# Masks of four self-attentions: an identity pass on TensorE against an add on VectorE

## Chip, cores and metric

One core of a Trainium2 chip. The metric is the device time of one launch in microseconds (us), median of three runs; "profiled execution" means the one execution whose trace is read here.

## What is computed

A Perceiver-like network of four layers over x of shape (8, 64, 512), which is 512 tokens of width 512, with a context of (8, 1024, 128). Each layer adds, one after the other, a cross-attention (x0 to x3), a self-attention (a0 to a3) and a feed-forward block (f0 to f3), each on the layer-normed x. The four self-attentions have 16 heads and head width 128; a0, a1 and a3 add a 64-wide rotary part to the scores, a2 has none and shares keys and values among four heads. Cut to what matters here (a3; a0, a1 and a2 are the same without the causal mask):

```
scores = jnp.einsum('bqhd,bkhd->bhqk', qf, k) * scale
scores = jnp.where(causal[None, None], scores, jnp.float32(-1e+30))
attn = jax.nn.softmax(scores, axis=-1)
o = jnp.einsum('bhqk,bkhd->bqhd', attn, v).reshape(b, s, H * VD)
```

A batch element has only 64 tokens, and the kernel computes the scores in tiles of 128 tokens, two batch elements at a time. So in all stages a mask is needed that keeps the two elements of a tile apart: 0 inside an element, -1e30 outside it ("full"), and in a3 also -1e30 above the diagonal ("causal").

## The kernel before, in words

All engines run their own hand-written program; the stages follow each other in one order, x0, a0, f0, x1 and so on, and named semaphores tie the engines together. Nothing is scheduled by a planner: the order on each engine is the order of the calls in its functions.

Tokens stand in four tiles of 128 (TT = 4). A head's scores are a PSUM bank of 128 x 512 float32: four 128 x 128 blocks side by side, one for each token tile, where query tile t meets key tile t alone.

**a0, a1, a3** (`roped`). TensorE goes through, for each head h: the keys of h (`key`), in most heads one rotary projection for a pair of later heads (`rope`, L805, 12 matmuls, or 3 for a0's keys), the transposes of the probabilities of head h-1 (`turn`, L1169), the values of h (`value`, L1162), the mix of h-1 (`mix`, L1178), the scores of h (`scores`, L1189 to L1194), the output projection of h-1 (`out`, L1207, 12 matmuls) and the query of h+1 (`query`, L805; 12 matmuls, 3 in a1). The last heads (14 and 15, and `out` of 15) have no rotary projection, and after the scores of head 15 only `out(14)` is left to do before `turn(15)`. The scores of a head are opened by one bfloat16 matmul that writes the mask into the whole bank, and the eight float32 matmuls are added onto it:

```
pe.matmul(bank[2].rearrange("p (t k) -> p t k", t=TT), identb[:, :], mask, start=True, stop=False)
```

VectorE goes through, for each head h: `normalise(h-1)` (L2721 sum, L2722 reciprocal, L2723 multiply), a piece of weight work for a later stage (`aside`, a1: L2648, a3: L2654 to L2656), the rotary products of the projection (`rope`, L2598, four to six instructions), `mixed(h-1)` (L2644, the low part of the head's output, for which the last four matmuls of `out(h-1)` wait) and `shift(h)` (L2714 row maximum of the bank, L2715 bank minus maximum into SBUF). ScalarE then takes the exponential (L1948), `normalise(h)` follows, and `turn(h)` on TensorE waits for it (semaphore "normed"). GpSimd adds the two rotary products (L3172, or L3175 and L3176) once VectorE's rope is done, and makes the low parts of the weights (L3126): "wo" for `out`, "wq" for the next query.

**a2** (`grouped`). TensorE: `turn(h-1)` (L1419), `scores(h)` (mask L1408, then four matmuls L1411), `mix(h-1)` (L1428), `query(h+1)` (L805, 12), `out(h-1)` (L1441, 12). VectorE: `shift(h)`, `mixed(h-1)` (L2774), `normalise(h)`. GpSimd: "wo" (L3126), one block of an int8 weight (L3247, L3248), "wq" (L3126). The exponential is L2119.

x2, the cross-attention with a causal mask, opens its scores in the same way (L1289), with an own function.

The step `shift` before:

```
then(dve.tensor_reduce(most, masked, AX.X, ALU.max))
dve.tensor_tensor(to, masked, spread(most.unsqueeze(2), [P, TT, P]), ALU.subtract
```

`then` puts a semaphore step behind an instruction and lets VectorE wait for it before it goes on. `maskb` is a bfloat16 copy of the two masks made once; the float32 masks are in `const`, read by `cst("full")` and `cst("causal")`.

## Time and profile before

| | us |
|---|---|
| median of 3 runs | 2475.92 (2474.38 to 2476.49) |
| profiled execution, its own time | 2475.22 |
| its span in the trace | 2473.4 |
| TensorE busy (matmuls) | 2367.2, 96% of the span |
| VectorE busy | 1530.7, 62% |
| ScalarE busy | 1165.6, 47% |
| GpSimd busy | 1080.5, 44% |

Start and end of the self-attention stages lie near 402 and 616 us (a0), 1210 and 1417 us (a1), 1604 and 1764 us (a2), 2201 and 2418 us (a3). The page's chain of work that ended last gives TensorE 56%, VectorE 23%, "issue" 9%, ScalarE 7% and GpSimd 5%. In the rows, PE is TensorE's matmul queue, PEld its weight loads, DVE VectorE, ACT ScalarE, POOL GpSimd. A matmul's own duration includes its way through the array, so what one costs the queue is read from the distance between starts.

### The profile page before, as it was taken

What the parts mean: (1) busy time and instruction counts of PE and PEld (TensorE: products, weight loads), DVE (VectorE), ACT (ScalarE), POOL (GpSimd) and SP (SyncE); (2) the same over time, 40 slices, a digit from 0 to 9 for tenths busy, and PEclk for the clock granted to TensorE, in tenths of its full rate; (3) what the DMA queues carried; (4) which work ended last, traced back from release to release, by engine and by line L of the source; (5) the groups of instructions that cost most, each with busy time, mean ns of one, the idle gap of its engine ahead of it and who ended that gap; (6) DMA issues with size and microseconds to landing.
All of it is one profiled execution on the core that took longest, in us unless ns stands there. A gap on an engine that the chain in (4) does not pass through costs nothing.

```text
span 2473.4 us, 36664 instructions
## 1 busy us (share of the span) xinstructions
PE 2367.2 (96%) x13799; PEld 1985.4 (80%) x13799; DVE 1530.7 (62%) x2538; ACT 1165.6 (47%) x2182; POOL 1080.5 (44%) x857
## 2 busy tenths in 40 slices
PE   9999999999998999999999999899889999999997
PEld 7899977887786769998788877788668999878884
DVE  6677745654225767775487765524754777457776
ACT  3566732443332346665344356434344666533433
POOL 2455522543444765553255306957211555324440
PEclk9999999999999999999999999999999999999999
DMA  8422221221333222213643253222133221423320
GB/s 284 157 92 93 77 86 38 66 63 39 90 97 135 94 79 69 72 66 137 205 136 107 88 168 113 71 89 89 38 150 108 70 83 53 155 86 105 97 84 18
DMA packets 87985, 244.09 MB, mean 99 GB/s; under 512 B 8867, under 2 KB 26275, under 8 KB 79504
## 3 DMA queue, kind: packets, MB, share of 16 engines
q1 hardware_dynamic: 75520, 186.82, 22.5%
q0 software_dynamic: 12304, 55.08, 6.6%
q8 instruction: 106, 1.74, 0.3%
q14 instruction: 55, 0.45, 0.1%
HBM read 211.43 MB, written 22.05 MB: 94 GB/s over the span
## 4 chain that ended last, share of the span: by engine, by line
PE 56%; DVE 23%; issue 9%; ACT 7%; POOL 5%; DMA 1%; ACTq 0%; SPq 0%; POOLq 0%; DVEq 0%
PE banks L805 12%; DVE arena L2437 9%; PE bank L805 8%; PE bank L1026 5%; PE banks L1484 5%; DVE arena_r L2544 5%; PE bank L1207 5%; ACT arena_r L1689 3%; PE bank L1509 3%; POOL arena L3226 2%; PE banks L1178 2%; ACT arena L1707 2%; PE banks L1022 2%; PE bank L1441 2%; PE banks L1193 2%
## 5 line engine op out<-in xcount | busy, mean ns | idle before, releaser
L3062 POOL TENSOR_TENSOR arena<-arena 128x1024 f32<-128x1024 f32 x192 | 364.2, 1897 | 420.8 <-DVE arena L2441 420.8
L805 PE MATMUL bank<-arena_r 128*128 128x256 f32 (+1 forms) x2747 | 444.5, 308 | 2.9 <-ACT arena_r L1689 2.6
L805 PEld LDWEIGHTS bank<-arena_r 128*128 128x128 f32 x2747 | 368.6, 189 | 23.5 <-issue 4.0
L1689 ACT ACTIVATE arena_r<-bank 128x512 fp32r<-128x512 f32 x448 | 264.0, 594 | 223.8 <-PE bank L988 169.6
L2544 DVE TENSOR_TENSOR arena_r<-bank,arena_r 128x512 fp32r<-128x512 f32 x384 | 263.4, 686 | 38.5 <-ACT arena_r L1689 37.8
L805 PE MATMUL banks<-arena_r,kv_r 128*128 128x512 f32 x768 | 256.1, 414 | 1.3 <-DVE arena L2497 1.3
L1707 ACT ACTIVATE arena<-banks,arena 128x1024 f32<-128x1024 f32 x192 | 214.4, 1117 | 76.9 <-DVE arena L2437 75.7
L1689 ACT ACTIVATE arena<-banks 128x512 f32<-128x512 f32 (+2 forms) x242 | 144.5, 601 | 215.5 <-PE banks L805 72.4
L2437 DVE TENSOR_REDUCE arena<-banks 128x1 f32<-128x1024 f32 x192 | 234.6, 1222 | 2.7 <-PE banks L805 1.0
L988 PE MATMUL bank<-const,arena 128*128 128x128 f32 x1536 | 229.6, 272 | 5.1 <-DVE kvT_r L2432 2.4
L805 PE MATMUL banks<-arena_r 128*128 128x512 f32 (+1 forms) x901 | 225.0, 393 | 7.9 <-DVE arena_r L2520 2.6
L988 PEld LDWEIGHTS bank<-const,arena 128*128 128x128 f32 x1536 | 182.6, 140 | 33.5 <-issue 5.5
L805 PEld LDWEIGHTS banks<-arena_r 128*128 128x128 f32 x901 | 167.3, 190 | 44.1 <-DVE arena_r L2520 3.2
L2598 DVE TENSOR_TENSOR arena<-banks,const 32x512 f32<-32x512 f32 (+2 forms) x212 | 145.7, 687 | 83.9 <-PE banks L805 79.2
L805 PE MATMUL banks<-arena_r,kvT_r 128*128 128x512 f32 x504 | 182.4, 396 | 0.6 <-POOL kvT_r L3126 0.6
L1689 ACT ACTIVATE arena_r<-banks 128x512 fp32r<-128x512 f32 x144 | 82.5, 597 | 164.7 <-PE banks L787 82.5
L1207 PE MATMUL bank<-arena_r 128*128 128x512 f32 x576 | 149.4, 409 | 4.8 <-DVE arena_r L2644 2.7
L805 PEld LDWEIGHTS banks<-arena_r,kv_r 128*128 128x128 f32 x768 | 130.5, 189 | 19.0 <-DVE arena L2497 2.1
L3126 POOL TENSOR_TENSOR arena_r<-wo,arena_r 128x512 fp32r<-128x512 f32 x48 | 74.1, 1543 | 136.6 <-ACT arena_r L1689 136.6
L1207 PEld LDWEIGHTS bank<-arena_r 128*128 128x128 f32 x576 | 107.3, 194 | 28.1 <-DVE arena_r L2644 4.2
L1026 PE MATMUL bank<-arena_r,kv_r 128*128 128x512 f32 x384 | 122.4, 436 | 0.0
L2441 DVE RECIPROCAL arena<-arena 128x1 f32<-128x1 f32 x192 | 31.5, 164 | 132.5 <-ACT arena L1707 132.5
(337 smaller groups left out, 4513.8 us busy)
## 6 DMA issues: line engine op xcount, KB each, us to landing
arena_r<-kvx SPq DMA_DIRECT2D x32, 1024.0 KB, 5.0
kvx<-arena_r SPq DMA_DIRECT2D x8, 2048.0 KB, 6.3
wo<-in_o_a SPq DMA_DIRECT2D x64, 256.0 KB, 2.6
wq_pair<-in_o_x SPq DMA_DIRECT2D x48, 320.0 KB, 4.2
wq<-in_q_a SPq DMA_DIRECT2D x48, 256.0 KB, 2.7
wq_pair<-in_q_x SPq DMA_DIRECT2D x16, 704.0 KB, 4.0
wq_pair<-in_q_x SPq DMA_DIRECT2D x8, 1216.0 KB, 6.4
arena<-in_q_x SPq DMA_DIRECT2D x8, 1216.0 KB, 5.2
```

Of the source, the lines that this page charges most:

```text
L805: m = pe.matmul(out, w, a, start=start and n == 0, stop=stop and n == len(parts) - 1)
L988: m = pe.transpose(out[:, j * P:(j + 1) * P], probs[n % 4][:, (4 * half + j) * P:(4 * half + j + 1) * P], ident)
L1026: return pe.matmul(acc[t][:, :], a[:, t, h // 2, :, :, h % 2].rearrange("p b s -> p (b s)"), w[h % 4], start=start, stop=stop)
L1207: m = pe.matmul(acc[t], parts[n][0][:, t * P:(t + 1) * P], parts[n][1], start=h == n == 0, stop=last and n == 2)
L1484: m = pe.matmul(bank[b][:, :], w[:, k * P:(k + 1) * P], x_part[:, k, :], start=n == k == 0, stop=n == len(terms) - 1 and k == KT - 1)
L1509: m = pe.matmul(acc[t][:, :], h_part[:, t * P:(t + 1) * P], w, start=False, stop=closing)
L1689: act.activation(out, in_, ACT.Copy).then_inc(sem(name), 1)
L1707: act.activation(probs[n % 4], two_banks(n % 2), ACT.Exp, bias=xneg[n % 4], accum_out=xsum[n % 4]).then_inc(sem("exp_done_x"), 1)
L2437: dve.tensor_reduce(xneg[n % 4], two_banks(n % 2), AX.XY, ALU.max, negate=True).then_inc(sem("xmax_done"), 1)
L2544: dve.tensor_tensor(pT_lo[g % 2][to], bank[4 + u % 2][:, :].rearrange("p (j c) -> p j c", j=4), pT_hi[g % 2][to].bitcast(F32), ALU.subtrac ...
L2598: return dve.tensor_tensor(out[to, :].rearrange("p (b s) -> p b s", b=B), product[rows, :].rearrange("p (b s) -> p b s", b=B), spread(tabl ...
L3062: pool.tensor_tensor(probs[n % 4], probs[n % 4], xinv[n % 4].broadcast_to([P, LK]), ALU.mult).then_inc(sem("normed_x"), 1)
```

## The change

The mask pass is taken out of `scores` in a0, a1, a3 and a2, and the first block's first matmul opens the bank in its place. `shift` gets one instruction more: it first adds the float32 mask to the bank and writes the sum to SBUF, then takes the maximum of that and subtracts it in place. x2 keeps its pass.

```diff
@@ roped, scores(h) on TensorE
-                    pe.matmul(bank[2].rearrange("p (t k) -> p t k", t=TT), identb[:, :], mask, start=True, stop=False)
                     for t in range(TT):
                         at_t = slice(t * P, (t + 1) * P)
-                        pe.matmul(bank[2][:, at_t], qn[:, at_t], kn[:, at_t], start=False, stop=False)
+                        pe.matmul(bank[2][:, at_t], qn[:, at_t], kn[:, at_t], start=t == 0, stop=False)
                         m = pe.matmul(bank[2][:, at_t], qr[:, at_t], kr[:, at_t], start=False, stop=t == TT - 1)
@@ grouped, scores(h) on TensorE
-                    pe.matmul(bank[1].rearrange("p (t k) -> p t k", t=TT), identb[:, :], mask, start=True, stop=False)
                     for t in range(TT):
                         at_t = slice(t * P, (t + 1) * P)
-                        m = pe.matmul(bank[1][:, at_t], gqn[0][:, at_t], gkn[h // G][:, at_t], start=False, stop=t == TT - 1)
+                        m = pe.matmul(bank[1][:, at_t], gqn[0][:, at_t], gkn[h // G][:, at_t], start=t == 0, stop=t == TT - 1)
@@ VectorE
-                    shift(h0, h, 2, sm)
+                    shift(h0, h, 2, sm, ATTN[st]["mask"])
...
-            def shift(h0, h, b, to):
+            def shift(h0, h, b, to, name):
+
                 n = h0 + h + 1
                 dve.wait_ge(sem("s_ready"), n)
-                masked, most = bank[b].rearrange("p (t k) -> p t k", t=TT), (smax, smax2)[h % 2]
-                then(dve.tensor_reduce(most, masked, AX.X, ALU.max))
-                dve.tensor_tensor(to, masked, spread(most.unsqueeze(2), [P, TT, P]), ALU.subtract
+                scores, most = bank[b].rearrange("p (t k) -> p t k", t=TT), (smax, smax2)[h % 2]
+                then(dve.tensor_tensor(to, scores, spread(cst(name)[:, None, :], [P, TT, P]), ALU.add))
+                then(dve.tensor_reduce(most, to, AX.X, ALU.max))
+                dve.tensor_tensor(to, to, spread(most.unsqueeze(2), [P, TT, P]), ALU.subtract
                                   ).then_inc(sem("shifted"), 1)
...
-                    shift(h0, h, 1, gpr[0])
+                    shift(h0, h, 1, gpr[0], "full")
```

## Rows read from the trace of the kernel before

**Rows 1.** The page's busy time by engine.
```profile
PE 2367.2 (96%) x13799; PEld 1985.4 (80%) x13799; DVE 1530.7 (62%) x2538; ACT 1165.6 (47%) x2182; POOL 1080.5 (44%) x857
```
**Rows 2.** One line's instructions, L1189: durations in ns, min/median/max.
```profile
L1189 PE MATMUL banks<-maskb,identb x48: 376/379/390, 421.7 to 2402.7; 128*128 128x512 bf16 x48
```
**Rows 3.** Timeline, weight loads, scores of a0's head 13: start us, us, what.
```profile
578.82 0.10 PEld L1189 LDWEIGHTS banks<-maskb,identb 128*128 128x128 bf16 x1
...
579.26 0.30 PEld L1193 LDWEIGHTS banks<-arena 128*128 128x128 f32 x2
579.48 0.30 PEld L1192 LDWEIGHTS banks<-arena 128*128 128x128 f32 x2
```
**Rows 4.** Lines of VectorE: durations in ns, and who waited for L2723 (us, times).
```profile
L2721 DVE TENSOR_REDUCE soft<-arena x64: 674/686/690, 426.0 to 2407.0; 128x4 f32<-128x512 f32 x64
...
L2598 DVE TENSOR_TENSOR arena<-banks,const x212: 670/691/697, 408.9 to 2381.9; 32x512 f32<-32x512 f32 x76, 64x512 f32<-64x512 f32 x22, 128x512 f32<-128x512 f32 x8
...
L2723 DVE TENSOR_TENSOR arena<-arena,soft x64: 691/692/1546, 427.0 to 2408.0; 128x512 f32<-128x512 f32 x64
...
  PEld banks L1169: 7.7, 7
```
**Rows 5.** Timeline, a0's last head.
```profile
606.38 0.69 DVE L2723 TENSOR_TENSOR arena<-arena,soft 128x512 f32<-128x512 f32 x1
606.87 1.35 POOL L3126 TENSOR_TENSOR arena_r<-wo,arena_r 128x512 fp32r<-128x512 f32 x1 [9.56 <-ACT arena_r L1689]
607.13 0.42 PEld L1169 LDWEIGHTS banks<-const,arena 128*128 128x128 f32 x4 [1.49 <-DVE arena L2723]
```
**Rows 6.** Timeline, a1's head 1.
```profile
1258.95 1.31 POOL L3126 TENSOR_TENSOR arena_r<-wo,arena_r 128x512 fp32r<-128x512 f32 x1 [0.61 <-ACT arena_r L1689]
...
1259.26 1.55 DVE L2723 TENSOR_TENSOR arena<-arena,soft 128x512 f32<-128x512 f32 x1
...
1261.27 0.59 PEld L1169 LDWEIGHTS banks<-const,arena 128*128 128x128 f32 x4
```
**Rows 7.** Timeline, a3's head 7, a head whose shift follows a rope of VectorE.
```profile
2309.76 0.68 DVE L2714 TENSOR_REDUCE soft<-banks 128x4 f32<-128x512 f32 x1
...
2310.57 1.29 POOL L3176 TENSOR_TENSOR arena<-arena 64x512 f32<-64x512 f32 x1
...
2312.79 0.69 DVE L2723 TENSOR_TENSOR arena<-arena,soft 128x512 f32<-128x512 f32 x1
...
2314.99 0.58 PEld L1169 LDWEIGHTS banks<-const,arena 128*128 128x128 f32 x4
```
**Rows 8.** Timeline, a1's head 14.
```profile
1400.61 0.69 DVE L2723 TENSOR_TENSOR arena<-arena,soft 128x512 f32<-128x512 f32 x1
...
1401.35 0.50 PEld L1169 LDWEIGHTS banks<-const,arena 128*128 128x128 f32 x4
```
**Rows 9.** Timeline, a2: head 7, then the last head.
```profile
1688.46 1.30 POOL L3247 TENSOR_TENSOR wq_pair<-wq_pair,arena 128x512 f32<-128x512 f32 x1
...
1690.34 0.69 DVE L2723 TENSOR_TENSOR arena<-arena,soft 128x512 f32<-128x512 f32 x1
...
1693.13 0.59 PEld L1419 LDWEIGHTS banks<-const,arena 128*128 128x128 f32 x4
...
1753.99 0.69 DVE L2723 TENSOR_TENSOR arena<-arena,soft 128x512 f32<-128x512 f32 x1
...
1755.05 0.59 PEld L1419 LDWEIGHTS banks<-const,arena 128*128 128x128 f32 x4
```
**Rows 10.** Timeline, a3's first heads: the last four matmuls of out(0).
```profile
2235.63 0.77 PEld L1207 LDWEIGHTS bank<-arena_r 128*128 128x128 f32 x4 [3.13 <-DVE arena_r L2644]
```
**Rows 11.** Stretch of a0's end with its granted clock; out(15) of a0, then of a1.
```profile
608.40:612.00 3.60, 2.84 (x10) 2.32 (x11) 0.69 (x1) 0.62 (x2) 0.00 (x0) 0.52 0.00 0
...
611.22 4.93 PE L1207 MATMUL bank<-arena_r 128*128 128x512 f32 x12 [0.69 <-ACT arena_r L1689]
...
1413.42 3.29 PE L1207 MATMUL bank<-arena_r 128*128 128x512 f32 x12 [0.69 <-ACT arena_r L1689]
```

More of the change, by code:

```diff
@@ L1090, in roped @@
                 pre = PRE[st]
-                mask = maskb[:, int(ATTN[st]["mask"] == "causal"), None, :].broadcast_to([P, TT, P])
                 def from_tokens(b, hi, lo, first=None):
@@ L1366, in grouped @@
                     "heads", "q", "kv", "kready", "split", "wsplit", "chunks"))
-                mask = maskb[:, 0, None, :].broadcast_to([P, TT, P])
                 def from_tokens(b, hi, lo, first=None):
```

## The prediction

> **What bounds the kernel now.** I read the page's busy table first: TensorE works 96% of the span, VectorE 62% [rows 1]. Then the timeline of one head in the middle of each of the four stages, to see whether TensorE ever waits there: it doesn't, its weight loads follow each other without a hole, so one head's time is the sum of TensorE's instructions. Then the lines by source, to see where TensorE does wait for the softmax chain: the turn of a head (L1169) waited for VectorE's L2723 only 7 times in 48 heads, 7.7 us together [rows 4]. Last, at each of the 64 heads, the distance between the end of L2723 and the turn's first load, which I call the cover; where the turn is waiting it is 0.05 us. The kernel is bound by TensorE in the bodies of the stages and by the chain scores, shift, exponential, normalise, turn at their ends. The change takes from the first and gives to the second, so both must be counted.
>
> **What it removes.** One bfloat16 matmul of 512 columns in each of 64 heads (48 in the three roped stages, 16 in a2) [rows 2]. Its 379 ns are the time through the array; its price is the distance between starts. From the mask's load to the second pair of score loads 0.44 us pass, from that pair to the next 0.22 (578.82, 579.26, 579.48) [rows 3]; without the mask both would be 0.22. So 0.22 us a head, 64 x 0.22 = **14.1 us** off TensorE's queue.
>
> **What it adds.** One VectorE tensor_tensor per head that reads PSUM and a constant. The nearest row is the rotary product from a bank and a constant, 691 ns; with 0.03 for the semaphore step I take 0.72 us. The maximum now reads SBUF, as L2721 does (686 ns), and the subtraction two SBUF tiles, as L2723 (692); from a bank and an SBUF tile L2598 takes 691, so the source makes no difference and these two cost what they did [rows 4]. 64 x 0.72 = 46 us more of VectorE work, at 62% busy, matters only in the chain to the turn.
>
> The Trainium skill ("VectorE: DVE Perf Modes", the section on the TRN2 errata) gives VectorE a shorter fixed term for an SBUF source than for a PSUM one, 58 against 120 cycles. That would be about 0.06 us back on each of the two, an estimate from that page, some 1.3 us over ten exposed heads; 692 from SBUF beside 691 from PSUM shows none of it, and the sum leaves it out.
>
> **A second cost, contention.** The subtraction changes its form. As L2723's form it reads two SBUF tiles, and this form shows what happens beside a GpSimd add: in a1's head 1 GpSimd began at 1258.95 and ended at 1260.26, L2723 came at 1259.26 and took 1.55 us, to 1260.81, that is to 0.55 after GpSimd's end; its median is 0.69 [rows 4, 6]. L2598, which reads one SBUF tile, never took over 697 ns in 212 [rows 4]. So the new add and maximum are safe, the new subtraction and the old L2723 are not, and the question is what GpSimd does when they come.
> - *Heads with a rope before the shift.* GpSimd's L3175 and L3176 start when VectorE's rope ends. In a3's head 7 the last ends at 2311.86; the new subtraction would come at 2309.76 + 1.44 = 2311.20, so it ends at 2311.86 + 0.55 = 2312.41 instead of 2311.16: 1.25 us, not 0.72. Cover: 2314.99 - 2313.48 = 1.51, less 0.05, less 0.22 as TensorE comes sooner while the rope sets VectorE's time: 1.24 [rows 7]. Just even; six such heads in a3 and one in a0: 0.1 us. In the others of a0 and a1 the cover is about 2.2.
> - *Heads without a rope.* The subtraction meets nothing, but L2723 moves. Before, it came 0.49 us before GpSimd's "wo" (606.38, 606.87) [rows 5]; 0.72 later in the chain it comes 0.23 behind it, waits as in [rows 6], and ends 0.55 after GpSimd: 606.65 + 1.29 + 0.55 = 608.49 instead of 607.07. Against TensorE, which is 0.22 ahead, that is 1.63 us. Mid-stage covers, read in the same way at every head, are 2.0 to 4.8 and hold it.
>
> **Where there is no cover**, every microsecond of the chain is paid:
> - the first head of each stage, where ScalarE's order ties GpSimd to the exponential so that nothing new collides: 4 x 0.72 = 2.9. In a3 head 1 TensorE also waits for VectorE's queue (3.13 us before out(0)'s last four, because normalise, aside and rope stand before L2644) [rows 10]; the shift's delay goes straight into it and takes head 1's 0.22: 0.2;
> - the last head of a0, a1 and a3 and a1's head 14 (its turn at 1401.35 is 0.05 behind L2723's end) [rows 5, 8]: 4 x 1.63 = 6.5;
> - a1's head 13, after a rope and one of the 7 that wait already [rows 4]: 1.25 + 0.22 = 1.5;
> - a1's head 1: end 1260.81, turn 1261.27, so 0.41 of cover [rows 6] against 1.27 + 0.22: 1.1;
> - a2's last head: cover 1755.05 - 1754.68 = 0.37, less 0.05, against 0.72: 0.4. Its other heads have 1693.13 - 1691.03 = 2.10 [rows 9] against 0.72 plus one wait of about 0.5 at the subtraction: nothing.
>
> Sum of losses 2.9 + 0.2 + 6.5 + 1.5 + 1.1 + 0.4 = 12.6, with the 0.1 for the heads just even 12.7. Net 12.7 - 14.1 = **-1.4 us**. On the profiled execution, 2475.22 (a span of 2473.4 and 1.8 around it), that gives 2473.8; on the median, 0.7 higher, **2474.5 us**.
>
> Bounds of what the trace doesn't show: the add costs from 0.67 to 0.70 us before its semaphore step (least and most of L2598's 212) [rows 4], 0.3 us over the eleven exposed places. The wait at a collision lies between 0 and 0.86 (L2723's median against its 1546 ns); over the six exposed places that hold it, 0 gives 4.9 us less loss (rival 1), and the upper end is what I took, since [rows 6] is the same pair of instructions in the same order.
>
> **Rivals.**
> 1. *No collisions.* The new order leaves VectorE ahead of GpSimd, or the in-place subtraction isn't held: all exposed places pay 0.72, or 0.94 after a rope. Loss 2.9 + 0.2 + 4 x 0.72 + 0.94 + 0.53 + 0.4 = 7.8, net -6.3, 2469.6 us. For it: L2723 now mostly comes first, and 0.23 us decides. Against it: every time GpSimd was 0.2 us or more ahead, L2723 was longer [rows 6]. Chance 0.25. The Trainium skill ("SBUF — State Buffer", Who interferes with whom) calls the port shared by the two engines an exclusive lock for whoever starts first, for VectorE instructions with two SBUF inputs; by it the collisions are there and the sum stands.
> 2. *TensorE's clock falls in more stage ends.* At a0's end the granted clock was 0.52, near the 1.2 GHz level, after the waits around the last turn, and out(15) took 4.93 us; in a1, after waits as long, it stayed at 1.00 and took 3.29 [rows 11]. With 1.4 us more idle, a1 and a2 may fall too: 2 x 1.64 = 3.3 us, 2477.8 us. Chance 0.13.
> 3. *Slower: a2's heads become bound by the chain.* If the subtraction, due near 1688.4, loses to L3247, which ends at 1689.76, it ends at 1690.31 and the chain is 1.76 us late: L2723 ends at 1692.79, while the turn is due at 1693.13 - 0.22 = 1692.91 [rows 9]. That still holds. If L2723 then meets GpSimd's "wq" as well (0.86), the turn comes 0.8 us late. So it decides where both collide in one head; in 14 heads it is +11 us, 2485 us. Against it: L2723 ran undisturbed in a2's head 7. Chance 0.11.
>
> **How the numbers follow.** The forecast holds 0.51, rivals 0.25, 0.13 and 0.11. About 0.2% (4.95 us) is what a measurement of this kernel can tell from no change. Faster by more: most of rival 1 and a tail of the forecast, 0.23. Slower by more: rival 3 and a little of rival 2, 0.13. Same: 0.64. The range takes in rival 1's centre and, above, rival 2 with some of its spread, 2469.0 to 2480.0, and leaves out rival 3 and rival 1's lower half.
>
> **What would show it.** In the changed profile: L1189 and L1408 gone; the middle heads of each stage shorter by 0.22 (a2 7.96 to 7.74, a1 11.15 to 10.93); shift three instructions of about 0.69; the new subtraction with a median of 0.69 and a cluster near 1.2 after ropes; L2723 up to 1.55 in many more heads than now; the turn waiting for L2723 about 9 to 15 times, near 20 us in all, the longest (about 2.9 where 1.49 stood) in the last heads. Wrong would be: any stage whose middle heads aren't 0.22 shorter (the cover is smaller than I read), last turns waiting only 2.2 us (no collisions, 2469.6), or a clock under 1.00 at the ends of a1 or a2.

## The result and the profile after

The changed kernel takes 2484.35 us (median of 8 runs, 2478.92 to 2486.77) against 2475.76 (8 runs, 2471.03 to 2476.96) for the kernel before on the same chip: ratio 1.0036, 95% interval 1.0027 to 1.0045. That is **8.6 us slower**; the forecast was 2474.5, with a range that ended at 2480.0. The profiled execution has a span of 2485.0 us.

Busy time by engine, from the page of the changed kernel:

```profile
PE 2364.6 (95%) x13735; PEld 1977.4 (80%) x13735; DVE 1617.1 (65%) x2602; ACT 1164.1 (47%) x2182; POOL 1084.6 (44%) x857
```

In what follows an instruction of VectorE is *held* when it comes while GpSimd is working and ends later for it, which I call a collision; *rope heads* are those whose shift follows a rope (the odd heads 1 to 13 of a0, a1 and a3). The 64 passes are gone (13799 matmuls to 13735). VectorE has 64 instructions more, and 86 us more of busy time [rows 1] where 64 x 0.69 is 44: the other 42 us are instructions that ran longer. In the chain of work that ended last, TensorE's share fell from 56% to 50% and VectorE's rose from 23% to 29%.

```profile
PE 50%; DVE 29%; issue 9%; ACT 6%; POOL 5%; DMA 1%; ACTq 0%; SPq 0%; DVEq 0%; POOLq 0%
```

The lines of the softmax chain: add, maximum, subtraction, normaliser's multiply (ns, min/median/max), and who waited for the last of them (us, times):

```profile
L2711 DVE TENSOR_TENSOR arena<-banks,const x64: 678/690/694, 424.2 to 2413.8; 128x512 f32<-128x512 f32 x64
...
L2712 DVE TENSOR_REDUCE soft<-arena x64: 685/686/689, 424.9 to 2414.5; 128x4 f32<-128x512 f32 x64
...
L2713 DVE TENSOR_TENSOR arena<-arena,soft x64: 691/693/1232, 425.7 to 2415.2; 128x512 f32<-128x512 f32 x64
...
L2721 DVE TENSOR_TENSOR arena<-arena,soft x64: 691/1544/1631, 428.0 to 2417.5; 128x512 f32<-128x512 f32 x64
  PEld banks L1168: 31.5, 26
```

The add costs its 0.69 us. Maximum and subtraction cost what they did at the median (686 and 693 ns), but 21 of the 64 subtractions take about 1.2 us. The median of the multiply went from 692 to 1544 ns [rows 4], and the turn (L1168) of the three roped stages now waits for it 26 times and 31.5 us, where it waited 7 times and 7.7. (Waits are those of the turn's weight loads; the rows of the matmul queue show the same waits about 0.4 us shorter.)

It is tempting to set these 23.8 us more against the 14.1 of the pass and to be content with +9.7, close to the 8.6 measured. That would be luck: not every one of these waits costs. In a3's head 7 the turn now waits 0.92 us, but the values behind it no longer wait 0.80 us for ScalarE, as they did before. Weight loads of TensorE, before and then changed:

```profile
2314.99 0.58 PEld L1169 LDWEIGHTS banks<-const,arena 128*128 128x128 f32 x4
2316.37 0.97 PEld L1162 LDWEIGHTS banks<-wk,arena 128*128 128x128 f32 x8 [0.80 <-ACT arena L1689]
```
```profile
2326.45 0.43 PEld L1168 LDWEIGHTS banks<-const,arena 128*128 128x128 f32 x4 [0.92 <-DVE arena L2721]
2326.97 0.97 PEld L1161 LDWEIGHTS banks<-wk,arena 128*128 128x128 f32 x8
```

The six such waits of a3 (5.5 us) and the six of about 0.2 us in a0 cost nothing, as the times of the stages below show.

**One head that shows it.** Timeline of the changed kernel, a1's head 7 (start us, duration us, what):

```profile
1326.00 1.30 POOL L3174 TENSOR_TENSOR arena<-arena 64x512 f32<-64x512 f32 x1
...
1326.62 1.22 DVE L2713 TENSOR_TENSOR arena<-arena,soft 128x512 f32<-128x512 f32 x1
1327.88 0.63 ACT L1944 ACTIVATE arena<-arena 128x512 f32<-128x512 f32 x1 [5.09 <-DVE arena L2713]
1328.42 0.61 ACT L1685 ACTIVATE arena_r<-wo 128x512 fp32r<-128x512 f32 x1
...
1329.18 1.30 POOL L3124 TENSOR_TENSOR arena_r<-wo,arena_r 128x512 fp32r<-128x512 f32 x1 [1.88 <-ACT arena_r L1685]
...
1329.48 1.54 DVE L2721 TENSOR_TENSOR arena<-arena,soft 128x512 f32<-128x512 f32 x1
...
1331.08 0.42 PEld L1168 LDWEIGHTS banks<-const,arena 128*128 128x128 f32 x4 [0.69 <-DVE arena L2721]
```

Read it from above. GpSimd's rope came before the subtraction, which ends 0.54 us after it (1327.84 against 1327.30) and is 0.53 us longer. Then the exponential; behind it, in ScalarE's order, the copy of wo; behind that GpSimd's low part of wo, 0.30 us ahead of the multiply, which again ends 0.54 us after GpSimd. Two collisions in one head. The same head in the kernel before:

```profile
1324.59 0.63 ACT L1689 ACTIVATE arena_r<-wo 128x512 fp32r<-128x512 f32 x1 [0.20 <-PE bank L1207]
...
1325.35 0.69 DVE L2723 TENSOR_TENSOR arena<-arena,soft 128x512 f32<-128x512 f32 x1
1325.37 1.85 POOL L3126 TENSOR_TENSOR arena_r<-wo,arena_r 128x512 fp32r<-128x512 f32 x1 [0.94 <-ACT arena_r L1689]
```

There the copy of wo waited for TensorE (0.20 us for L1207), VectorE came first by 0.02 us, and it was GpSimd that took 1.85 us instead of 1.3. I had read the durations of VectorE and not those of GpSimd.

**By stage.** The distance between turns, read at the first weight load of each turn, tells where the time went. ("First to last turn" leaves out what stands ahead of the first turn and behind the last.) "After the last turn" runs to the next pause of TensorE of more than 1.2 us, which is the same place in every kernel here. All are us, as a difference to the kernel before; the forecast's column sums its own steps. The other columns are experiments below.

| stretch | forecast | changed | wo first | filled waits | bank operands |
|---|---|---|---|---|---|
| first turns, four stages | +2.0 | +2.2 | +2.2 | +2.2 | +2.0 |
| a0, first to last turn | -1.6 | -1.7 | -1.7 | -1.6 | -2.6 |
| a1, first turn to head 12 | -1.5 | **+0.8** | -2.3 | +0.8 | -2.4 |
| a1, head 12 to last turn | +4.1 | **+6.4** | +3.6 | +4.8 | +1.2 |
| a2, first to last turn | -2.9 | -2.3 | -2.2 | -1.8 | -2.4 |
| a3, first to last turn | -1.4 | -1.4 | -1.5 | -1.4 | -2.9 |
| after the last turn of a0 | 0 | +1.2 | 0.0 | -2.4 | -0.3 |
| after the last turn of a1 | 0 | **+3.0** | +2.0 | 0.0 | +0.3 |
| after the last turn of a3 | 0 | +1.1 | +0.9 | -1.5 | -1.5 |
| sum | -1.3 | +9.3 | +1.0 | -0.9 | -8.6 |

(First turns: the gap ahead of the turn's first load, longer by 3.1 us over the four stages in the changed kernel, less 4 x 0.22 for the pass.) The changed column differs from the difference of the two spans, 11.6, by what lies between the stages, which the change doesn't touch. Nearly all of the miss is in a1 and behind last turns.

**The clock.** Stretches of the changed kernel at a1's end (start:end, length, busy time of the engines with their counts, granted clock, DMA share, GB/s), then TensorE in the last of them:

```profile
1395.00:1400.00 5.00, 2.04 (x11) 1.84 (x11) 3.63 (x4) 3.11 (x7) 2.88 (x4) 0.84 0.18 52
1400.00:1405.00 5.00, 5.00 (x33) 4.80 (x33) 1.59 (x3) 1.19 (x2) 0.23 (x1) 0.82 0.37 121
...
1420.00:1425.00 5.00, 3.63 (x13) 2.73 (x12) 1.60 (x6) 1.19 (x2) 0.00 (x0) 0.50 0.00 0
```
```profile
1398.16 0.97 PE L1168 MATMUL banks<-const,arena 128*128 128x128 f32 x4 [2.96 <-DVE arena L2721]
1398.93 1.91 PE L1161 MATMUL banks<-wk,arena 128*128 128x128 f32 x8
...
1409.99 1.06 PE L1161 MATMUL banks<-wk,arena 128*128 128x128 f32 x8
...
1419.25 1.11 PE L1168 MATMUL banks<-const,arena 128*128 128x128 f32 x4 [2.70 <-DVE arena L2721]
1421.05 2.07 PE L1177 MATMUL banks<-arena 128*128 128x128 f32 x8 [0.69 <-ACT arena L1685]
1423.81 5.44 PE L1205 MATMUL bank<-arena_r 128*128 128x512 f32 x12 [0.69 <-ACT arena_r L1685]
```

After the wait of 2.96 us ahead of head 13's turn (3.38 at the weight loads) the granted clock fell: the same eight matmuls of L1161 took 1.91 us there and 1.06 one head later. After the last turn's wait the stretch is at 0.50, the 1.2 GHz level, and out(15) takes 5.44 us against the 3.29 of [rows 11].

### The profile page after: what moved, and what is told of

Same layout as the page of the kernel before. It is cut to its first block, busy times and chain, and to the rows that moved or that the text cites. A ratio compares the mean times of both kernels' runs of the same rounds, so it can differ in the third digit from the quotient of the medians.

```text
span 2485.0 us, 36600 instructions
## 1 busy us (share of the span) xinstructions
PE 2364.6 (95%) x13735; PEld 1977.4 (80%) x13735; DVE 1617.1 (65%) x2602; ACT 1164.1 (47%) x2182; POOL 1084.6 (44%) x857
## 4 chain that ended last, share of the span: by engine, by line
PE 50%; DVE 29%; issue 9%; ACT 6%; POOL 5%; DMA 1%; ACTq 0%; SPq 0%; DVEq 0%; POOLq 0%
PE banks L805 9%; PE bank L805 9%; DVE arena L2433 8%; PE bank L1026 5%; PE banks L1480 5%; DVE arena_r L2540 5%; DVE arena L2594 4%; PE bank L1205 3%; ACT arena_r L1685 3%; PE bank L1505 3%; POOL arena L3224 2%; PE banks L1022 2%; PE bank L1437 2%; ACT arena L1703 2%; POOL wq_pair L3221 1%
## 5 line engine op out<-in xcount | busy, mean ns | idle before, releaser
L1944 ACT ACTIVATE arena<-arena 128x512 f32<-128x512 f32 x48 | 30.3, 632 | 211.7 <-DVE arena L2713 211.7
L3124 POOL TENSOR_TENSOR arena_r<-wo,arena_r 128x512 fp32r<-128x512 f32 x48 | 62.4, 1300 | 144.4 <-ACT arena_r L1685 144.4
```

## The experiments

My theory at this point, **A**: the changed kernel pays for collisions with GpSimd at both VectorE instructions of the chain that read two SBUF tiles, for the add in the heads without cover, and for TensorE's clock in the longer waits. The rivals are named run by run. The kernel before was measured again beside every group of runs (medians 2474.99 to 2476.52), and each ratio is to the one of its own group; a difference by medians between groups carries about 1 us of that.

### 1. The gain alone

No pass and no add. This kernel leaves the masks of the four stages out of the computation.

```diff
-                then(dve.tensor_tensor(to, scores, spread(cst(name)[:, None, :], [P, TT, P]), ALU.add))
-                then(dve.tensor_reduce(most, to, AX.X, ALU.max))
-                dve.tensor_tensor(to, to, spread(most.unsqueeze(2), [P, TT, P]), ALU.subtract
+                then(dve.tensor_reduce(most, scores, AX.X, ALU.max))
+                dve.tensor_tensor(to, scores, spread(most.unsqueeze(2), [P, TT, P]), ALU.subtract
```

> The mask is left out of the four self-attentions: no TensorE pass and no add on VectorE, shift has its two old instructions. Both theories give TensorE's share alone: 64 x 0.22 = 14.1 us less than before, 2461.7 us, with every middle head 0.22 shorter and the last turns waiting as before (1.5 us). If it gives under 10 us, the pass was worth less than its distance between starts.

Measured: 2463.03 us, ratio 0.9940 (0.9923 to 0.9956), so 12.5 us off where 14.1 was forecast. The turn waited 7 times, 9.2 us. The 14.1 lies inside the interval (11 to 19 us), and the price of the pass was right or nearly so.

This run shows one thing more. With no add at all, the multiply is held in 19 of the 48 roped heads (2 in the kernel before, 45 in the changed kernel), all of them rope heads. Timeline of a1's head 7 here:

```profile
1319.22 0.63 ACT L1685 ACTIVATE arena_r<-wo 128x512 fp32r<-128x512 f32 x1
...
1319.99 1.30 POOL L3123 TENSOR_TENSOR arena_r<-wo,arena_r 128x512 fp32r<-128x512 f32 x1 [0.73 <-ACT arena_r L1685]
...
1320.19 1.66 DVE L2720 TENSOR_TENSOR arena<-arena,soft 128x512 f32<-128x512 f32 x1
```

In a rope head VectorE's rope sets the time of the chain. Without the pass TensorE, and with it wo, comes 0.22 us sooner against that chain. That is more than the 0.02 us by which VectorE had come first. Taking the pass away is enough to bring this collision. Here it mostly finds cover; in a1's head 13 the turn waits 1.81 us instead of 0.67.

### 2. The cost alone

The kernel before with its pass, and the changed kernel's three instructions in the shift: the add on top, with maximum and subtraction reading its sum.

```diff
                     pe.matmul(bank[2].rearrange("p (t k) -> p t k", t=TT), identb[:, :], mask, start=True, stop=False)
...
+                then(dve.tensor_tensor(to, scores, spread(cst(name)[:, None, :], [P, TT, P]), ALU.add))
```

> The TensorE pass stays and VectorE adds the mask as well, in the changed kernel's three instructions. Theory A (two collisions with GpSimd lengthen the chain from 3.74 to 5.4 to 5.8 us, and TensorE's clock falls in the longer waits): about 22 us of the changed kernel's losses less what 0.22 more time per head covers, so 2491 to 2497 us. Theory B (only the added 0.72 us in the chain, no collisions): 11 exposed places x 0.72 = 8 us, 2484 us.

Measured: 2492.99 us, ratio 1.0066 (1.0049 to 1.0083), +17.4 us on the before of these runs (2475.55). The interval is 12 to 20 us. The forecast's 12.7 counts TensorE 0.22 us ahead in six places; with the pass kept that falls away, which makes it about 11.4 (an estimate from the prediction's own terms). So the added VectorE work costs more than forecast, and the step that failed is on this side. Cost and gain together make +4.9 by the medians, not 8.6. Each of the two is uncertain by about 4 us, so these runs don't show that the two effects strengthen each other.

### 3. Four corners: who reads two SBUF tiles

Two edits to the changed kernel, each alone and both together. On the subtraction's side the add writes its sum back into the PSUM bank, and maximum and subtraction read it there. On the multiply's side (a0, a1, a3) the exponential writes bank 2, and the normaliser's sum and multiply read it there. No instruction is added or taken out; only which of them have two SBUF inputs differs. The subtraction's side:

```diff
-                then(dve.tensor_tensor(to, scores, spread(cst(name)[:, None, :], [P, TT, P]), ALU.add))
-                then(dve.tensor_reduce(most, to, AX.X, ALU.max))
-                dve.tensor_tensor(to, to, spread(most.unsqueeze(2), [P, TT, P]), ALU.subtract
+                then(dve.tensor_tensor(scores, scores, spread(cst(name)[:, None, :], [P, TT, P]), ALU.add))
+                then(dve.tensor_reduce(most, scores, AX.X, ALU.max))
+                dve.tensor_tensor(to, scores, spread(most.unsqueeze(2), [P, TT, P]), ALU.subtract
```

> The changed kernel, but the add writes back into the PSUM bank, and the maximum and the subtraction read the bank as they did before; the subtraction then reads one SBUF tile only. Theory A: the subtraction is 0.69 everywhere, the chain after a rope falls from 5.83 to about 5.3, a1's odd heads lose most of their wait: 3 to 5 us under the changed kernel, 2480 us. Theory B: the same as the changed kernel, 2484.

The multiply's side:

```diff
-                    act.activation(pr[:, :, :], sm[:, :, :], ACT.Exp, scale=c["scale"]).then_inc(sem("exp_done"), 1)
+                    act.activation(bank[2].rearrange("p (t k) -> p t k", t=TT), sm[:, :, :], ACT.Exp, scale=c["scale"]).then_inc(sem("exp_done"), 1)
...
-                dve.tensor_tensor(to, to, spread(sinv.unsqueeze(2), [P, TT, P]), ALU.mult).then_inc(sem("normed"), 1)
+                dve.tensor_tensor(to, exps, spread(sinv.unsqueeze(2), [P, TT, P]), ALU.mult).then_inc(sem("normed"), 1)
```

> The changed kernel with only the exponential's side on the bank: in a0, a1 and a3 the exponential writes PSUM bank 2, the normaliser's sum and multiply read it there; the add still writes SBUF and the subtraction still has two SBUF inputs. With the kernel that has only the subtraction on the bank (2480.0, 4.4 us under the changed one) and the one with both (2467.7, 16.7 under) this is the fourth corner. Theory A (the two collisions cost separately, the multiply's the more because it happens in all heads without a rope too, the last heads among them): 10 to 13 us under the changed kernel, 2471.5 to 2474.5, ratio to before 0.998 to 0.9995. Theory B (each collision covers for the other, and only both removed gain): 2477 or more.

Both sides:

> As bank_sub, and in a0, a1 and a3 the exponential is written into the bank too, so that the sum and the multiply of the normaliser read PSUM and no VectorE instruction of the chain reads two SBUF tiles. Theory A: no collision is left, the chain is 3.74 + 0.72 = 4.46 in every head, a1's heads are 0.22 shorter than before, the last turns wait about 2.2: 2469.6 us. Theory B: the same as the changed kernel, 2484.

And the multiply's side in the kernel before, with its mask pass:

> The kernel before, mask pass and all, with one thing changed: the exponential of a0, a1 and a3 writes into PSUM bank 2, and the sum and the normaliser's multiply read it there and write SBUF, so that no VectorE instruction of these chains has two SBUF inputs. It tells how much of the gain of the kernel with bank operands belongs to the change's mask add and how much the kernel before had lying there. Theory A (collisions with GpSimd were rare in the kernel before and met cover: one in a1's head 1 with 0.41 us left): within 2 us of the kernel before, 2473.5 to 2476, ratio 0.999 to 1.000; bank operands then matter only once the add has moved the chain onto GpSimd. Theory B (the bank operands are a gain by themselves, whatever the mask): 2467 to 2469, ratio 0.997.

| kernel | median us | ratio to before (95%) | chain, rope heads | chain, others |
|---|---|---|---|---|
| changed | 2484.35 | 1.0036 (1.0027, 1.0045) | 5.83 | 5.24 to 5.40 |
| subtraction from the bank | 2479.99 | 1.0017 (1.0007, 1.0027) | 5.32 | 5.25 to 5.41 |
| multiply from the bank | 2468.21 | 0.9966 (0.9952, 0.9979) | 4.95 | 4.43 |
| both | 2467.68 | 0.9962 (0.9948, 0.9975) | 4.44 | 4.45 |
| before, multiply from the bank | 2474.33 | 0.9992 (0.9981, 1.0002) | 3.70 | 3.71 |

(The chain runs from the start of shift to the end of the multiply; in the kernel before it is 3.73. All are of a0, a1 and a3. First heads, where the multiply took about 0.8 us at most, are not in "others".) In the corner with both, no instruction of these chains is held, in a2 neither. Its subtraction and multiply:

```profile
L2713 DVE TENSOR_TENSOR arena<-banks,soft x64: 691/691/693, 424.1 to 2400.6; 128x512 f32<-128x512 f32 x64
...
L2722 DVE TENSOR_TENSOR arena<-banks,soft x48: 691/691/693, 426.4 to 2402.9; 128x512 f32<-128x512 f32 x48
...
  PEld banks L1168: 14.0, 8
```

So the collisions are what made this change a loss: without them the same idea is 0.38% faster than the kernel before, and the turn waits 8 times instead of 26. They cost 16.7 us by the medians, what they do to the clock included. The multiply's side alone gave 16.1 us where 10 to 13 were expected; the subtraction's gave 4.4, inside its range. Nearly all of it hangs on the multiply: with it alone on the bank the time is that of both within the intervals, though the subtraction still reaches 1227 ns in rope heads, since a chain of 4.95 fits under the cover there and one of 5.83 doesn't in a1. In the kernel before, the same edit gives nothing that can be told from zero: the collisions came with the change. In rope heads either half of it is enough: the add with the pass kept (experiment 2, where 45 multiplies are held) or the missing pass without an add (experiment 1). In the other heads it takes the add, which moves the multiply behind GpSimd's start.

By the Trainium skill ("SBUF — State Buffer", Who interferes with whom) a VectorE instruction with two SBUF inputs contends with a GpSimd instruction that reads SBUF, because its second input comes through a read interface that the two share under an exclusive lock, and one with at most one SBUF input doesn't contend. The durations of the corners agree, form by form: 691 to 693 ns from the bank beside 1544 from SBUF.

### 4. The step that failed, by itself

In the changed kernel, ScalarE makes the copy of wo ahead of the exponential in a1's odd heads. Only ScalarE's order changes.

```diff
+                    first = st == "a1" and h >= 2 and h % 2 == 0
+                    if first:
+                        output_weights(st, h - 1)
                     if h:
                         soft(h - 1)
-                    if h >= 2:
+                    if h >= 2 and not first:
                         output_weights(st, h - 1)
```

> The changed kernel; in a1's odd heads 1 to 13 ScalarE makes its bfloat16-like high part of wo ahead of the exponential instead of behind it, nothing else. It tests the step of the prediction that failed: GpSimd's low part of wo was taken as tied to TensorE, while in the changed kernel's trace it starts 0.30 us before L2721 in these heads, because ScalarE's copy of wo stands behind the exponential. Theory A (that order makes a second collision: chain 5.83 us where one collision alone gives about 5.0): L2721 takes 0.69 again in a1's odd heads, the chain from the add to its end 4.9 to 5.1, the turn's wait of 0.69 goes, a pair of heads in a1 goes from 22.37 to about 21.7 to 21.9, and the time is 3 to 5 us under the changed kernel's 2484.3, 2479.3 to 2481.3, ratio to before 1.0015 to 1.0025. Theory B (the rope's collision at the subtraction holds the chain by itself): L2721 stays at 1.5 and the time at 2483 to 2485.

Measured: 2477.29 us, ratio 1.0005 (0.9996 to 1.0014), so 7.1 us off the changed kernel by the medians. Timeline of a1's head 7:

```profile
1321.66 1.22 DVE L2716 TENSOR_TENSOR arena<-arena,soft 128x512 f32<-128x512 f32 x1
1322.29 0.63 ACT L1685 ACTIVATE arena_r<-wo 128x512 fp32r<-128x512 f32 x1 [4.02 <-PE bank L1205]
1322.91 0.63 ACT L1944 ACTIVATE arena<-arena 128x512 f32<-128x512 f32 x1
1323.07 1.31 POOL L3127 TENSOR_TENSOR arena_r<-wo,arena_r 128x512 fp32r<-128x512 f32 x1 [0.74 <-ACT arena_r L1685]
...
1324.51 0.84 DVE L2724 TENSOR_TENSOR arena<-arena,soft 128x512 f32<-128x512 f32 x1
```

GpSimd's wo ends at 1324.38, before the multiply comes. The chain is 5.08 us instead of 5.83, and a pair of a1's heads takes 21.88 us where it took 22.38 (before: 22.31), the whole gain of two passes. The rope's collision at the subtraction is still there, so rival B falls. It gave more than the 3 to 5 us expected, and the table by stage says where: 3.1 us in the body of a1, as expected, 2.8 more between head 12 and the last turn, and 2.4 after the last turns. Head 13's turn waited 1.82 us instead of 2.96 (2.24 instead of 3.38 at the weight loads), and the clock held:

```profile
1391.01 0.65 PE L1168 MATMUL banks<-const,arena 128*128 128x128 f32 x4 [1.82 <-DVE arena L2724]
1391.50 1.06 PE L1161 MATMUL banks<-wk,arena 128*128 128x128 f32 x8
```

A single reordering in seven heads takes back most of the loss.

### 5. The clock, with a control

The changed kernel, with matmuls of unused data while TensorE waits for the turn: 20 ahead of head 15's in a0, a1 and a3, and in a1 20 ahead of head 13's and 10 ahead of head 14's.

```diff
                 def turn(h):
+                    n = {15: 20, 14: 10 * (st == "a1"), 13: 20 * (st == "a1")}.get(h, 0)
+                    if n:
+                        pe.wait_ge(sem("shifted"), h0 + h + 1)
+                        unread(2, n)
                     pe.wait_ge(sem("normed"), h0 + h + 1)
```

> The changed kernel with nothing changed but this: while TensorE waits for the turn, it runs matmuls of unused data into the bank that the turn is going to write: 20 of them ahead of the turn of head 15 in a0, a1 and a3, 20 ahead of head 13 and 10 ahead of head 14 in a1. They begin once the subtraction of that head has read its bank and should end before L2721 does; the chain to the turn gets no shorter. Theory A (besides the waits, part of the loss is TensorE's clock, which falls to the 1.2 GHz level around the long waits: matmuls of a1's heads 13 to 15, its end and a0's end run at about half speed for several us): the granted clock stays at or near 1.00 in 1395 to 1430 us, out(15) of a1 takes 3.3 us again where the changed kernel's took 5.4, and the time is 6 to 11 us under the changed kernel's 2484.3, 2473 to 2478, ratio to the kernel before 0.999 to 1.001. Theory B (the loss is the waits alone, the clock only follows them): within 1 us of the changed kernel, 2483 to 2485, or a little above it for the work added.

The same edit in the kernel before:

> The kernel before with the same unused matmuls as in the run that filled TensorE's waits in the changed kernel (20 ahead of the turn of head 15 in a0, a1 and a3, and in a1 20 ahead of head 13 and 10 ahead of head 14). The control for that run, which was 7.7 us under the changed kernel. Theory A (it is the change that lengthened the waits enough for the clock to fall in a1; before, only a0's end ran at the 1.2 GHz level, which is worth about 1.6 us, 4.93 against 3.29 of one out): 2473.5 to 2476.5, at most 2.5 us under the kernel before. Theory B (the clock cost as much before, and the filling is a gain by itself whatever the mask): 6 us or more under it, 2470 or less.

Measured: 2476.68 us with the changed kernel, ratio 0.9995 (0.9986 to 1.0004), so 7.7 us off it; 2476.52 with the kernel before, ratio 1.0005 (0.9996 to 1.0014), no gain. Stretches of a1's end in the first, and its out(15):

```profile
1395.00:1400.00 5.00, 5.00 (x41) 4.82 (x42) 2.54 (x4) 1.79 (x3) 1.16 (x3) 1.00 0.52 170
1400.00:1405.00 5.00, 4.76 (x28) 3.65 (x27) 4.20 (x6) 2.45 (x4) 1.28 (x1) 1.00 0.00 2
...
1415.00:1420.00 5.00, 3.63 (x18) 2.67 (x18) 2.97 (x8) 1.19 (x2) 0.00 (x0) 1.00 0.01 3
1420.00:1425.00 5.00, 5.00 (x43) 4.05 (x43) 4.83 (x16) 0.00 (x0) 0.00 (x0) 1.00 0.00 0
```
```profile
1417.61 3.29 PE L1209 MATMUL bank<-arena_r 128*128 128x512 f32 x12 [0.69 <-ACT arena_r L1689]
```

The clock stays at 1.00 and out(15) is 3.29 us again, with the chain of a1's head 15 as long as in the changed kernel (5.36 us). The rival, that the clock only follows the waits and costs nothing, falls. The control isn't a clean one: in the kernel before, the matmuls of unused data are longer than the waits of a1's heads 13 and 14 (0.67 and 0.13 us) and push them back, so that a1 from head 12 to the last turn takes 3.2 us longer there, while the stretches after the last turns of a0, a1 and a3 are 2.3, 1.1 and 1.4 us shorter. Its zero is a sum of the two. It shows that filling isn't a gain by itself, and not how little the clock cost before. The table by stage shows how much it did: filled, the changed kernel is 2.4 and 1.5 us *under the kernel before* behind the last turns of a0 and a3 (out(15) takes 3.28 us in both, where it took 4.93 and 5.49). These 3.9 us are clock that the kernel before had lost as well, so the 7.7 us are not all a price of the change.

### 6. Where the loss lies

The changed kernel with the pass and the old shift kept in a1 alone.

```diff
+def masked_on_pe(st, h):
+    return st == "a1"
```

> The changed kernel, but a1 alone keeps the TensorE pass and the old shift (maximum and subtraction from the bank); a0, a2 and a3 have the add on VectorE. Theory A (a1 holds the whole loss, because its heads have no cover; the other stages gain 1.4 to 2.3 us each, as the times of the turns show: -1.7 in a0, -2.3 in a2, -1.4 in a3, with the mix up to 0.6 for the ends): 2470 to 2473, ratio to before 0.998 to 0.999. Theory B (the loss is spread, each stage pays in its first and last head what it gains in its middle): 2480 to 2483, ratio 1.002 or more.

Measured: 2473.87 us, ratio 0.9988 (0.9979 to 0.9998). The other three stages together gain a little; a1 alone turns it into a loss of 0.36%. Against the kernel before of its own runs (2476.52) it is 2.7 us faster. By the ratio that is in A's range, by the median 0.9 us above it, and far from B's.

### 7. A version that beats both

From the kernel with bank operands on both sides, ten heads keep the pass and have no add: 0 and 15 of each stage, 13 and 14 of a1.

```diff
+def masked_on_pe(st, h):
+    return h in (0, H - 1) or st == "a1" and h >= H - 3
```

> The kernel with bank operands (the add written back into the bank, maximum and subtraction from it, exponential into bank 2; 2467.7 us), but the heads whose chain has no cover keep the TensorE pass and have no add: heads 0 and 15 of each of the four stages and a1's 13 and 14, ten heads. The other 54 have the add. Theory A (in an exposed head the add costs its 0.72 and gives back the pass's 0.22, with no collision any more): 10 x 0.5 = 5.0 us under the kernel with bank operands, 2461.5 to 2464.5, ratio to before 0.994 to 0.9955. Theory B (the exposed heads already lose nothing once the collisions are gone, or the wait only moves to the next instruction): within 1.5 us of 2467.7.

Measured: 2462.51 us, ratio 0.9936 (0.9923 to 0.9950), the fastest kernel of the study, 0.64% under the kernel before. Against the kernel without this choice that is 5.2 us by the medians and 6.4 by the ratios (5.0 expected). The ratio is that of experiment 1, which adds no mask at all (0.9940), with the masks in place. Not all of the gain comes from the mask: behind the last turns of a0 and a3 the clock held, and out(15) took 3.29 us in both where the kernel before took 4.93 and 5.49. That is 2.4 and 1.5 us, though the turns waited as long as before (1.46 and 1.47 us). The turn waits as in the kernel before:

```profile
  PEld banks L1174: 7.5, 7
```

Last, the same kernel with unused matmuls ahead of the last turns, into bank 1:

```diff
+                    n = 20 * (h == H - 1)
+                    if n:
+                        pe.wait_ge(sem("shifted"), h0 + h + 1)
+                        unread(1, n)
```

> The kernel with bank operands that keeps the TensorE pass in the ten exposed heads (2462.5), and 20 unused matmuls into PSUM bank 1 while TensorE waits for the turn of head 15 in a0, a1 and a3. Theory A (there the granted clock is already 1.00 at 606, 1395 to 1420 and 2400 to 2415 us of its trace, so nothing is left to gain): within 1.5 us of 2462.5, and the loss of clock in a1's last 5 us (0.66), which lies behind the stage's TensorE work, stays. Theory B (more activity ahead of the ends carries the clock further): 2 us or more faster, 2460.5 or less.

Measured: 2465.07 us, ratio 0.9957 (0.9944 to 0.9971). Not faster but 2.6 us slower by the medians, 1 us outside what A allowed, and 5 by the ratios; the intervals just overlap. B falls. The clock was at 1.00 at these places already, so there was none left to win, and 20 matmuls are longer than the wait (1.47 us): in a1 the distance from head 14's turn to the last grew from 8.86 to 9.71 us.

## Why the prediction was wrong

- **The pass, 0.22 us a head: right in a0, a1 and a3.** 12.5 us measured alone, 14.1 forecast; pairs of heads in a0 and a3 fell from 24.81 to 24.36 and from 24.50 to 24.07. In a2 a head fell from 7.97 to 7.81 on average, 0.16 instead of 0.22, and 0.15 with the mask left out; why it is less there was not tested.
- **The add, 0.72 us, sources of no account: right.** 690 ns; maximum 686 from SBUF and 691 from the bank, subtraction 693 where nothing holds it.
- **Contention, where it strikes: right for the subtraction after a rope** (1.22 us, ending 0.55 behind GpSimd as worked out) **and for the multiply in heads without one** (about 1.6 us; the turn's loads waited 3.12 us in the last heads, just the 1.49 + 1.63 of the prediction's term; its list of signs says about 2.9). One reading behind it was too wide: "every time GpSimd was 0.2 us or more ahead, L2723 was longer" doesn't hold for L3248 in a2, which was 0.50 us ahead in most heads while L2723 took 0.69.
- **The step that failed** is "Heads with a rope before the shift": it priced them at 1.25 us, one collision, and said that for GpSimd "in the others of a0 and a1 the cover is about 2.2". I had GpSimd's low part of wo fixed to TensorE's time there, as it is in the kernel before, where ScalarE's copy waits for out. Once the exponential is the later of the two, wo comes behind the exponential and moves with the chain, so the multiply meets it as it does in the other heads. The chain grew by 2.1 us (3.73 to 5.83), and the prediction's 1.25 is a subtraction's delay with nothing behind it. In a1 the cover was 2.17, less the passes that TensorE is ahead: gone. Forecast for a1 up to head 12: -1.5; measured +0.8. Head 13, priced at 1.5, paid the second collision as well. Experiment 4 undid just this. Experiment 1 adds that the two were so close that even the missing pass alone makes them meet.
- **Luck in a3 and a0.** The same second collision struck a3's six rope heads, which the prediction called "just even" on a delay of 1.25 us and a cover of 1.24. Their chain grew by 2.1, and yet a3 came out at the -1.4 forecast, because the 0.80 us that the values had waited for ScalarE behind the turn gave way. Two errors cancelled: a wait of TensorE further on is cover too, and it was not counted. In a0 the turn's new waits of about 0.2 us were made good right behind it.
- **Rival 2, in size the second half of the miss,** was under-rated: a chance of 0.13 and 3.3 us. I put the fall of the clock only behind the last turns of a1 and a2. It came behind a1's (+3.0 us), made a0's and a3's ends a little worse (+1.2, +1.1), and struck inside a1 after head 13, where I had not looked since the wait there was forecast shorter. a2 stayed free. Inside a1 the fall goes with the longer wait: it came after head 13's waits of 3.38, 2.98 and 2.91 us (changed, cost alone, subtraction from the bank) and not after 2.24, 2.11 and 1.81 (wo first, multiply from the bank, gain alone). Behind a1's last turn it does not. There the turn waited 3.10 us in the kernel with pass and add and the clock held, and 1.49 us in the one with neither and it fell. The last turn and out(15), first with pass and add, then with neither:

```profile
1422.97 0.66 PE L1169 MATMUL banks<-const,arena 128*128 128x128 f32 x4 [2.68 <-DVE arena L2724]
...
1426.15 3.28 PE L1207 MATMUL bank<-arena_r 128*128 128x512 f32 x12 [0.69 <-ACT arena_r L1689]
```
```profile
1404.27 0.66 PE L1168 MATMUL banks<-const,arena 128*128 128x128 f32 x4 [1.06 <-DVE arena L2720]
...
1407.58 5.49 PE L1205 MATMUL bank<-arena_r 128*128 128x512 f32 x12 [0.69 <-ACT arena_r L1685]
```

  In all five unfilled kernels that keep the pass in a1's last heads out(15) took 3.3 us, in all six that lack it 4.7 to 5.5. So the fall there goes with the missing pass, or with where that moves the work in time, and not with the collisions. Its price does not follow the wait either: +0.3 us with both operands on the bank (wait 2.21), +2.1 without masks (1.49), +3.0 in the changed kernel (3.12). With one trace each, its cause stays open. Experiment 5 took 7.7 us off without removing a single collision, so collisions and clock are not separate prices, but how much of the 16.7 us goes by way of the clock stays open.
- **Rival 1 (no collisions, 2469.6)** did not happen, but its price was near when the collisions were taken away: 2467.7. **Rival 3 (a2 bound by the chain)** did not happen: the chain in a2 is 4.46 to 4.55 and heads 1 to 14 have a cover of about 1.5. It was a matter of 0.10 us: in the changed kernel the subtraction came that much ahead of GpSimd's L3245, while in experiment 2, with the pass kept, it came 0.12 behind it in ten heads and took 1.7 us.
- **The profile's signs.** I had written that any stage whose middle heads aren't 0.22 shorter would mean a cover smaller than I read, and that a clock under 1.00 at a1's end would be wrong. Both signs are there, and both point at a1.

What stays open besides: single traces differ by 1 to 2 us in stretches that no edit touches, so the terms of the table by stage under 1 us are not certain. How much of the gain of experiment 5 was given back by its own matmuls was not measured.

## What to carry to other kernels

When a step is made later, every instruction on the other engines that was held by something else until now can become tied to it: look up the order of each queue for what stands behind the delayed instruction, and ask again which of its two waits comes last. Read both sides of a shared resource: GpSimd's 1.85 us beside an undisturbed VectorE said as plainly as VectorE's 1.55 elsewhere that the two were 0.02 us from changing places. Before counting a new wait as a loss, look whether an old one behind it has gone. And a step moved off a saturated engine onto the dependent chain is worth doing head by head: under cover it is free, without cover it costs its whole length, and the best kernel here does both.

## What the runs showed of the hardware beyond what was expected

- The hold works both ways. Where VectorE is second to a tensor_tensor of GpSimd, it ends 0.54 to 0.56 us after GpSimd, in all 419 cases in the 14 traces here, whether GpSimd's instruction takes 0.45 or 1.3 us (1327.84 and 1331.02 in the head shown, behind 1327.30 and 1330.48). Where GpSimd is second, its add is 0.46 to 0.55 us longer if VectorE was at most 0.1 us ahead: 1.85 in the head shown of before, and 1.76 in the changed kernel's a2. Timeline of the changed kernel, a2:

```profile
1700.26 0.69 DVE L2713 TENSOR_TENSOR arena<-arena,soft 128x512 f32<-128x512 f32 x1
1700.36 1.76 POOL L3245 TENSOR_TENSOR wq_pair<-wq_pair,arena 128x512 f32<-128x512 f32 x1
...
1702.21 1.92 POOL L3246 TENSOR_SCALAR arena<-wq_pair 128x512 bf16<-128x512 f32 x1
...
1702.59 0.78 DVE L2721 TENSOR_TENSOR arena<-arena,soft 128x512 f32<-128x512 f32 x1
```

- A GpSimd instruction with one tensor input and a bfloat16 result (1.92 us) holds VectorE for its first part alone. The multiply takes 0.78 where it comes 0.38 us after it (above), 1.07 where it comes 0.08 after it (below, head 5 of a2 in the kernel before), and 0.69 where it comes 0.48 us or more after it. In all 67 cases that were held, VectorE's end less its 0.69 us lies 0.46 to 0.47 us behind GpSimd's start. The Trainium skill ("SBUF — State Buffer", Who interferes with whom) makes every GpSimd instruction that reads SBUF a party to the lock. The traces agree for this one too, but not for its whole length.

```profile
1674.34 1.92 POOL L3248 TENSOR_SCALAR arena<-wq_pair 128x512 bf16<-128x512 f32 x1
1674.42 1.07 DVE L2723 TENSOR_TENSOR arena<-arena,soft 128x512 f32<-128x512 f32 x1
```

- An add whose output goes back into the bank that it reads takes 699 ns (median) against 690 into SBUF, and the exponential into a bank instead of SBUF made the chain no longer (3.71 against 3.73 us): moving an intermediate to PSUM costs practically nothing here and takes it out of GpSimd's way.
